# The maximum pass of a two-batch attention layer with k_hi alone, as two 64-row matmuls side by side

## The chip, the cores and the metric

The kernel runs on one core of a Trainium2 chip, as one launch. The metric is device time in microseconds (us), the median of several runs. The engines are named as in the profile: PE is TensorE's matmuls, PEld its weight loads, DVE is VectorE, ACT is ScalarE, POOL is GpSimd and SP is SyncE, which issues all transfers here.

## The reference, cut to what matters

The input is a picture of 2 x 64 x 48 positions with 512 channels. It is group-normalised, passed through an attention layer with 8 heads and a relative position bias, and added to itself.

```python
x_flat = x.reshape(b, s, d)                      # s = 64 * 48 = 3072 positions
qkv = x_flat @ w_qkv                             # 512 -> 3 * 512
q, k, v = (qkv[0], qkv[1], qkv[2])               # [2, 8 heads, 3072, 64]
attn = jnp.einsum('bhqd,bhkd->bhqk', q, k) * 64 ** -0.5
attn = attn + _rel_bias(rel_row_tab, rel_col_tab, h, w)[None]
attn = jax.nn.softmax(attn, axis=-1)
out = jnp.einsum('bhqk,bhkd->bhqd', attn, v)
out = transpose(out).reshape(b, s, d) @ w_out
return x + out
```

What the softmax subtracts from a row of scores before the exponential cancels in its quotient; it only has to lie near the row's maximum.

## The kernel before

**Three stages.** First the input is normalised and multiplied by `w_qkv`, and q, k and v go to scratch tensors in DRAM. Then comes the attention, 16 heads one after another (2 pictures x 8). Then the output is multiplied by `w_out`. q and k are stored in two parts each, `hi` (rounded to the type of the one-pass float32 matmul, "fp32r") and `lo` (the rest), as `[head, hi or lo, 64, 3072]`.

**A group.** Each head has 3072 queries, worked on in six groups `g` of 512 (`NG = 6`). A group takes 12 steps `s` (`NP = 12`). In step `s` TensorE computes the transposed scores of 256 keys against the 512 queries into one slot of PSUM (`score_pair`: for each half of 128 keys two matmuls of 256 columns, L579, and one of 512, L583), ACT takes their exponential (L733), and one step later TensorE multiplies the exponentials by v (`products`, L596). The products are in full float32, with 64 columns of the array each: the two matmuls of a pair stand on the two column halves, and each appears in the profile as two instructions.

**The maximum pass.** Before a group's scores can be taken, the largest score of each of its queries is needed, since it goes into the scores as one more row of the contraction. So while group `g` is worked on, the maxima of group `g+1` are computed in 12 units (`NU = 12`: four tiles of 128 queries, three column blocks of 1024 keys). In `max_unit` TensorE computes a unit's scores without the bias as two matmuls of 512 columns into the two banks of a slot (L549). The contraction has 128 rows: `q_hi` stands twice, on partitions 0 to 63 and 64 to 127, and `k_mov` holds k_hi above k_lo. DVE adds the bias table and takes the maximum in one instruction (L1008), and after the third unit of a tile a short reduction (L1014). `max_rows` (L558), in step 11, turns the 512 maxima into a row; it waits for all 12 units.

**The order on TensorE** is written out: in each step the scores, then the units that `UNIT_STEP` gives to the step, then the products of the step before.

```python
UNIT_STEP = [0, 1, 1, 3, 3, 4, 5, 6, 6, 8, 8, 9]
FILLS = [f for s in range(NP) for f in [("S", s)] + [("M", u) for u in range(NU) if UNIT_STEP[u] == s]]
NSLOT = 3
```

So steps 0, 4, 5 and 9 have one unit, steps 1, 3, 6 and 8 have two, and steps 2, 7, 10 and 11 have none. Scores and units share three slots of two PSUM banks in the order of `FILLS`; a slot is filled again when ACT (scores) or DVE (units) has read it. Two more small steps, `row_sums` (L604) and `broadcast` (L611, one matmul with 64 columns of the array and 512 moving columns, as two instructions), finish the group before.

**The other engines.** DVE also adds exponentials (L1028), merges sums (L1035, L1037), and makes bias rows in steps 10 and 11 of every group but `g = 1` (`low_rows`, L987). POOL adds exponentials (L840) and builds bias tables (L803) and row sums (L816) for coming groups and heads. ACT also copies bias rows into `k_rows` (L719).

**Transfers.** SP loads per head `k_mov` (three transfers of 1024 keys, `load_k`, L356, for the next head when the units that read the old ones are filled), `k_st` (the same, for the scores), v and the tables; per group `q_hi`, `q_rows`, and two copies of k_hi into `k_rows` (`copy_k_hi`, L377), which come from `k_mov` in SBUF and so wait for it.

Of the kernel before, what the change touches and what calls it, by code (L numbers as in the profile page):

```python
# [34 lines left out]
F32 = mybir.dt.float32  # L35
F32R = mybir.dt.float32r
# [6 lines left out]
HEADS, D = 8, 64  # L43
S = IMG_H * IMG_W
NIT = B * HEADS
CB = 16
NCB = IMG_W // CB
TR = 128 // CB
NA = IMG_H // TR
KU = S // NCB  # L50
GT = 4
GQ = GT * 128
NG = S // GQ
# [4 lines left out]
NQB = GQ // (QB * CB)  # L58
# [51 lines left out]
def attention_kernel(nc, xT, w_qkv, w_out, row_win, col_win, row_rows, col_rows, col_less, neg_lo,  # L110
                     onehots, ident_in, avg_in, outT):
    with ExitStack() as ctx:
        def sb(name, shape, dt=F32, stack=ctx):
            return stack.enter_context(nc.sbuf_tensor(name, shape, dt))

        def sem(name):
            return ctx.enter_context(nc.semaphore(name))

        q_dram = nc.dram_tensor("q_scratch", [NIT, 2, D, S], F32).ap()
        k_dram = nc.dram_tensor("k_scratch", [NIT, 2, D, S], F32).ap()  # L120
# [20 lines left out]
        with ExitStack() as two:  # L141

            bias = sb("bias", [128, NCB, NCB, UR * CB], BF16, two)

            rows = sb("rows", [128, ND, WR * CB], F32R, two)
            rows_sum = sb("rows_sum", [128, WR * CB], F32, two)
            k_mov = sb("k_mov", [128, S], F32R, two)
            k_st = sb("k_st", [128, S], F32R, two)
            k_rows = sb("k_rows", [128, 2, NQB, S], F32R, two)
            q_hi = sb("q_hi", [128, 3, GQ], F32R, two)  # L150
            q_rows = sb("q_rows", [128, 2, GQ], F32R, two)
            v_sb = sb("v_sb", [128, S // 128, D], F32, two)
            pT = sb("pT", [128, PT, 2, GQ], F32, two)
            junk = sb("junk", [128, NCB, KU], BF16, two)
            acc_d = sb("acc_d", [128, 2, GQ], F32, two)
            acc_p = sb("acc_p", [128, 2, GQ], F32, two)
            acc = sb("acc", [128, GQ], F32, two)
            diag = sb("diag", [128, GT, 128], F32, two)
            ident_r = sb("ident_r", [128, 128], F32R, two)
            ones = sb("ones", [128, D], F32, two)  # L160
            row_t = sb("row_t", [128, UR], F32, two)
            col_t = sb("col_t", [128, NCB, NCB, CB], F32, two)
            rrow_t = sb("rrow_t", [128, WR], F32, two)
            rcol_t = sb("rcol_t", [128, ND, CB], F32, two)
            rless_t = sb("rless_t", [128, ND, CB], F32, two)
            neg_lo_t = sb("neg_lo_t", [128, 1], F32, two)
            o_sum = sb("o_sum", [D, GQ], F32, two)
            o_out = sb("o_out", [D, GQ], F32, two)
            maxes = sb("maxes", [128, 2, GT, NCB], F32, two)
            neg_max = sb("neg_max", [128, 2, GT], F32R, two)  # L170
            inv_t = sb("inv_t", [128, GT], F32, two)
# [15 lines left out]
        ps_slot = [ps[:, 2 * i:2 * i + 2, :] for i in range(NSLOT)]  # L187
# [32 lines left out]
        k_mov_in = [sem(f"k_mov_in{c}") for c in range(NCB)]  # L220
        k_st_in = [sem(f"k_st_in{c}") for c in range(NCB)]
        k_rows_in = [sem(f"k_rows_in{k}") for k in range(2)]
# [41 lines left out]
        def wait(eng, s, value):  # L264

            if not (isinstance(value, int) and value <= 0):
                eng.wait_ge(s, value)
# [26 lines left out]
        def after(it, g):  # L294
            return (it, g + 1) if g + 1 < NG else (it + 1, 0)

        def before(it, g):
            return (it, g - 1) if g > 0 else (it - 1, NG - 1)
# [16 lines left out]
        def _(sp):  # L315
# [35 lines left out]
                sp.wait_ge(v_stored[s], VST0 + 16 * B * NTT)  # L351
            sp.wait_ge(proj_done, PROJ0 + NM * B * NTT)

            def load_k(tensor, done, it, c):

                sp.dma_start(tensor[:, c * KU:(c + 1) * KU].bitcast(F32),  # L356
                             k_dram[it, :, :, c * KU:(c + 1) * KU].rearrange("l d n -> (l d) n")
                             ).then_inc(done[c], 16)

            def load_v(it, c):  # L360
                n = NA * 128
                sp.dma_start(v_sb[:, c * NA:(c + 1) * NA, :],
                             v_dram[it, c * n:(c + 1) * n, :].rearrange("(j p) d -> p j d", p=128)
                             ).then_inc(v_in[c], 16)

            def load_q_hi(it, g):
                for half in range(2):
                    sp.dma_start(q_hi[half * D:(half + 1) * D, g % 3].bitcast(F32),
                                 q_dram[it, 0, :, g * GQ:(g + 1) * GQ]).then_inc(q_hi_in[g % 3], 16)

            def load_q_lo(it, g):
                sp.dma_start(q_rows[0:D, g % 2].bitcast(F32),
                             q_dram[it, 1, :, g * GQ:(g + 1) * GQ]).then_inc(q_lo_in[g % 2], 16)

            def copy_k_hi(it, g):
                for qb in range(NQB):
                    sp.dma_start(k_rows[0:D, g % 2, qb].bitcast(F32), k_mov[0:D].bitcast(F32)  # L377
                                 ).then_inc(k_rows_in[g % 2], 16)

            def load_bias_tables(it):  # L380
                sp.dma_start(row_t[:], row_win[it]).then_inc(bias_in, 16)
                sp.dma_start(col_t[:], col_win[it]).then_inc(bias_in, 16)

            def load_row_tables(it):
                sp.dma_start(rrow_t[:], row_rows[it]).then_inc(rows_in, 16)
                sp.dma_start(rcol_t[:], col_rows[it]).then_inc(rows_in, 16)
                sp.dma_start(rless_t[:], col_less[it]).then_inc(rows_in, 16)
# [5 lines left out]
            load_bias_tables(0)  # L393
            load_q_hi(0, 0)
            for c in range(NCB):
                load_k(k_mov, k_mov_in, 0, c)
            load_row_tables(0)
            load_q_lo(0, 0)
            load_q_hi(0, 1)
            for c in range(NCB):  # L400
                load_k(k_st, k_st_in, 0, c)
            for c in range(NCB):
                sp.wait_ge(k_mov_in[c], 16)
            copy_k_hi(0, 0)
            for c in range(NCB):
                load_v(0, c)
# [1 line left out]
            def head(it, first, last):  # L408
                for g in range(NG):
                    G = it * NG + g  # L410
                    wait(sp, pair_filled, NP * G)
                    if g + 1 < NG or not last:
                        load_q_lo(*after(it, g))
                        if g + 1 == NG:
                            for c in range(NCB):
                                sp.wait_ge(k_mov_in[c], 16 * (it + 2))
                        copy_k_hi(*after(it, g))
                    if g + 2 < NG or not last:
                        load_q_hi(*after(*after(it, g)))
                    if g == 1 and not last:  # L420
                        sp.wait_ge(rows_summed, ND * (it + 1))
                        load_row_tables(it + 1)
                        sp.wait_ge(bias_ready, NCB * NCB * (it + 1))
                        load_bias_tables(it + 1)
                    if g == NG - 2 and not last:
                        sp.wait_ge(k_rows_in[1], 16 * NQB * NG // 2 * (it + 1))
                        for c in range(NCB):

                            sp.wait_ge(unit_filled, NU * (G + 2) - NCB + c + 1)
                            load_k(k_mov, k_mov_in, it + 1, c)  # L430
                    if not (first and g == 0):
                        sp.wait_ge(o_scaled, G)
                        pit, pg = before(it, g)
                        sp.dma_start(o_dram[pit, :, pg * GQ:(pg + 1) * GQ], o_out[:]).then_inc(o_stored, 16)
                    if g == NG - 1 and not last:
                        for c in range(NCB):

                            sp.wait_ge(pair_filled, NP * G + NP // NCB * (c + 1))
                            load_k(k_st, k_st_in, it + 1, c)
                            sp.wait_ge(pair_used, NP * G + NP // NCB * (c + 1))  # L440
                            load_v(it + 1, c)

# [41 lines left out]
        def _(pe):  # L484
# [56 lines left out]
            def max_unit(it, g, u, slot):  # L541

                t, c = u // NCB, u % NCB
                if u == 0:
                    pe.wait_ge(q_hi_in[g % 3], 32 * (NG // 3 * it + g // 3 + 1))
                if g == 0 and t == 0:
                    pe.wait_ge(k_mov_in[c], 16 * (it + 1))
                for half in range(2):
                    mm = nc.tensor.matmul(  # L549
                        ps_slot[slot][:, half, :], q_hi[:, g % 3, t * 128:(t + 1) * 128],  # L550
                        k_mov[:, c * KU + half * 512:c * KU + (half + 1) * 512], start=True, stop=True)
                mm.then_inc(unit_filled, 1)

            def max_rows(it, g):
# [625 lines left out]
```

## Time and the profile before

| | |
|---|---|
| time, median of 3 runs | 3994.82 us (3993.27 to 3995.57) |
| profiled execution, first to last instruction | 3992.8 us |
| mean granted TensorE clock | 0.988 of full speed |
| PE busy | 3779.2 us, 95% of the span |
| DVE / ACT / POOL busy | 2984.6 us (75%) / 2183.2 us (55%) / 2234.8 us (56%) |

The trace is one execution. Its span is the time between its first and its last instruction, and it is the only time that the profile gives for that execution; the median of the runs lies 2.0 us above it. PE's busy time counts pipelined matmuls whose ends are modelled: two matmuls that follow each other overlap in it, so the distance between starts tells more than the durations. "Idle before" an instruction is the time in which its engine had nothing to do, with what ended it.

### The profile page before, as it was taken

How to read it: one execution, taken by the hardware profiler on the slowest of the kernel's cores; microseconds unless marked ns; L12 is line 12 of the kernel's file. 1: busy time of each engine (PE TensorE's matmuls, PEld its weight loads, DVE VectorE, ACT ScalarE, POOL GpSimd, SP SyncE). 2: the span in 40 equal slices, each digit the busy share in tenths (PEclk: the TensorE clock that was granted, in tenths of full speed). 3: DMA queues.
4: the chain of work that ended last, by engine and by line, in shares of the span. 5: the costliest groups of instructions: out<-in, count | busy, mean ns of one | idle time of the engine just before them, and what ended most of it. 6: DMA issues, size and time to landing. Idle time of an engine off the chain costs nothing.

```text
span 3992.8 us, 55345 instructions
## 1 busy us (share of the span) xinstructions
PE 3779.2 (95%) x17480; PEld 2177.4 (55%) x17480; DVE 2984.6 (75%) x4107; ACT 2183.2 (55%) x2180; POOL 2234.8 (56%) x1109
## 2 busy tenths in 40 slices
PE   5999699999999999999999999999999999999979
PEld 4888455555555555555555555555555555555557
DVE  6222478887878788888788888888787878788734
ACT  2222266665666556566666566666566666666521
POOL 0000356676766676667666666666666767676420
PEclk9999799999999999999999999999999999999989
DMA  6656623333332324242334243333333332333246
GB/s 224 166 161 163 165 46 83 86 80 91 77 85 69 90 63 107 64 105 58 91 67 104 65 104 66 89 68 89 74 78 91 80 90 68 84 74 93 61 143 248
DMA packets 221552, 390.12 MB, mean 98 GB/s; under 512 B 124640, under 2 KB 126944, under 8 KB 207968
## 3 DMA queue, kind: packets, MB, share of 16 engines
q1 hardware_dynamic: 221280, 386.54, 38.6%
q8 instruction: 165, 2.70, 0.3%
q14 instruction: 107, 0.88, 0.1%
HBM read 147.39 MB, written 88.08 MB: 59 GB/s over the span
## 4 chain that ended last, share of the span: by engine, by line
PE 80%; issue 9%; DVE 9%; DMA 1%; POOL 0%; ACT 0%; DVEq 0%; SPq 0%; POOLq 0%; ACTq 0%
PE ps L596 23%; PE ps L579 15%; PE ps L549 12%; PE ps L583 11%; PE ps L523 10%; DVE junk L1008 4%; PE ps L665 3%; PE ps L604 2%; DVE acc_d L1028 2%; PE ps L611 2%; DVE rows L987 2%; PE ps L558 1%; DMA v_stage<-in_w_qkv 1%; POOL bias L803 0%; DVE maxes L1008 0%
## 5 line engine op out<-in xcount | busy, mean ns | idle before, releaser
L733 ACT ACTIVATE pT<-ps 128x1024 f32<-128x1024 f32 x1152 | 1181.9, 1026 | 1154.8 <-PE ps L583 1149.4
L1008 DVE CUSTOM_DVE_ANT_0 junk<-ps,bias 128x1024 bf16<-128x1024 f32 x1152 | 1377.6, 1221 | 505.5 <-PE ps L549 500.8
L840 POOL TENSOR_TENSOR acc_p<-acc_p,pT 128x1024 f32<-128x1024 f32 x384 | 985.8, 2567 | 672.8 <-ACT pT L733 672.8
L579 PEld LDWEIGHTS ps<-q_rows,k_rows 127*128 127x128 f32 x4608 | 785.0, 190 | 867.9 <-issue 622.1
L596 PE MATMUL ps<-pT,v_sb 128*64 128x512 f32 x4608 | 1245.5, 619 | 0.6 <-DVE o_sum L1046 0.4
L579 PE MATMUL ps<-q_rows,k_rows 127*128 127x256 f32 x4608 | 1036.1, 306 | 34.6 <-issue 34.4
L583 PE MATMUL ps<-q_hi,k_st 128*128 128x512 f32 x2304 | 911.6, 396 | 0.0
L549 PE MATMUL ps<-k_mov,q_hi 128*128 128x512 f32 x2304 | 677.3, 399 | 52.0 <-DVE maxes L1008 39.8
L719 ACT ACTIVATE k_rows<-rows 64x1024 fp32r<-64x1024 f32 x576 | 608.1, 1056 | 30.5 <-DVE rows L987 16.4
L1028 DVE TENSOR_TENSOR acc_d<-acc_d,pT 128x1024 f32<-128x1024 f32 x384 | 589.5, 1535 | 39.4 <-ACT pT L733 34.3
L803 POOL TENSOR_TENSOR bias<-row_t,col_t 128x1920 bf16<-128x1920 f32 x144 | 539.4, 3747 | 4.7 <-DMA col_t<-in_col_win 4.3
L549 PEld LDWEIGHTS ps<-k_mov,q_hi 128*128 128x128 f32 x2304 | 432.9, 190 | 140.1 <-DVE maxes L1008 65.0
L840 POOL TENSOR_TENSOR acc_p<-pT 128x1024 f32<-128x1024 f32 x96 | 227.9, 2374 | 441.6 <-ACT pT L733 441.6
L583 PEld LDWEIGHTS ps<-q_hi,k_st 128*128 128x128 f32 x2304 | 434.4, 189 | 0.0
L596 PEld LDWEIGHTS ps<-pT,v_sb 128*64 128x64 f32 x4608 | 228.0, 135 | 373.8 <-issue 355.2
L987 DVE SCALAR_TENSOR_TENSOR rows<-rows,neg_lo_t,rows_sum 64x896 fp32r<-64x896 f32 x156 | 323.4, 2074 | 20.6 <-ACT rows L745 16.6
L816 POOL TENSOR_TENSOR rows_sum<-rrow_t,rcol_t 128x1792 f32<-128x1792 f32 x78 | 253.3, 3247 | 3.5 <-POOL rcol_t L824 2.3
L796 POOL MEMSET ones<- 128x64 f32 x1 | 0.2, 152 | 448.1 <-DMA v_scratch<-v_stage 448.1
L849 POOL TENSOR_SCALAR diag<-ident,inv_t 128x128 f32<-128x128 f32 x384 | 226.7, 608 | 31.9 <-DVE inv_t L1041 31.2
L964 DVE SCALAR_TENSOR_TENSOR qk_stage<-ps,qk_stage 128x512 fp32r<-128x512 f32 x96 | 65.1, 690 | 147.4 <-ACT qk_stage L695 147.4
L523 PE MATMUL ps<-x_hi,w_hi 128*128 128x512 f32 x384 | 150.6, 392 | 8.2 <-DVE x_lo L953 7.9
L695 ACT ACTIVATE qk_stage<-ps 128x512 fp32r<-128x512 f32 x96 | 57.2, 596 | 178.3 <-PE ps L523 174.4
(74 smaller groups left out, 2751.1 us busy)
## 6 DMA issues: line engine op xcount, KB each, us to landing
k_rows<-k_mov SPq DMA_DIRECT2D x192, 768.0 KB, 9.2
q_scratch<-qk_stage SPq DMA_DIRECT2D x96, 256.0 KB, 3.8
k_scratch<-qk_stage SPq DMA_DIRECT2D x96, 256.0 KB, 3.2
q_hi<-q_scratch SPq DMA_DIRECT2D x192, 128.0 KB, 8.3
k_mov<-k_scratch SPq DMA_DIRECT2D x48, 512.0 KB, 3.9
k_st<-k_scratch SPq DMA_DIRECT2D x48, 512.0 KB, 4.2
x_sb<-in_xT SPq DMA_DIRECT2D x8, 1536.0 KB, 11.3
v_scratch<-v_stage SPq DMA_DIRECT2D x48, 256.0 KB, 2.6
```

The lines of the kernel that those rows point to most:

```text
L523: mm = nc.tensor.matmul(bank, lhs, rhs, start=(k == 0), stop=(k == len(steps) - 1))
L549: mm = nc.tensor.matmul(ps_slot[slot][:, half, :], q_hi[:, g % 3, t * 128:(t + 1) * 128], k_mov[:, c * KU + half * 512:c * KU + (half + 1) ...
L579: nc.tensor.matmul(bank[:, qb * n:(qb + 1) * n], k_rows[0:KB, g % 2, qb, j * 128:(j + 1) * 128], q_rows[0:KB, g % 2, qb * n:(qb + 1) * n], ...
L583: mm = nc.tensor.matmul(bank, k_st[:, j * 128:(j + 1) * 128], q_hi[:, g % 3, :], start=False, stop=True, skip_group_check=True)
L596: mm = nc.tensor.matmul(ps_o[h * D:(h + 1) * D, :], v_sb[:, 2 * s + h, :], pT[:, s % PT, h, :], start=(s == 0), stop=(s == NP - 1))
L719: nc.scalar.activation(k_rows[D:128, g % 2, qb, c * KU:(c + 1) * KU], rows[D:128, c - g // 2 + NCB - 1, first_row * CB:first_row * CB + KU ...
L733: nc.scalar.activation(pT[:, s % PT], ps_slot[slot], ACT.Exp).then_inc(exp_done, 1)
L803: nc.gpsimd.tensor_tensor(bias[:, cb, kb, :].rearrange("p (u j) -> p u j", j=CB), row_t[:].unsqueeze(2).to_broadcast([128, UR, CB]), col_t ...
L840: nc.gpsimd.tensor_tensor(acc_p[:], src, pT[:, s % PT], ALU.add).then_inc(pool_added, 1)
L987: nc.vector.scalar_tensor_tensor(out=r, in0=r.bitcast(F32), scalar=neg_lo_t[D:128], in1=sums[D:128, at], op0=ALU.mult, op1=ALU.add).then_i ...
L1008: nc.vector.tensor_tensor_reduce(out=junk[:, c, :], in0=ps_slot[slot].rearrange("p a n -> p (a n)"), in1=bias[:, cb, c, row:row + KU], sca ...
L1028: nc.vector.tensor_tensor(acc_d[:], src, pT[:, s % PT], ALU.add).then_inc(dve_added, 1)
```

## The change

The maximum pass uses k_hi alone. `k_mov` is half as wide: of each block of 1024 keys the first 512 stand on partitions 0 to 63 and the last 512 on partitions 64 to 127. The two matmuls of a unit contract over 64 rows each, one on the upper and one on the lower half of the array, each into a bank of its own. The copies of k_hi into `k_rows` come from DRAM, and SP's waits for `k_mov` go.

```diff
-            k_mov = sb("k_mov", [128, S], F32R, two)
+            k_mov = sb("k_mov", [128, S // 2], F32R, two)
...
+            def load_k_mov(it, c):
+                for half in range(2):
+                    at = c * KU + half * 512
+                    sp.dma_start(k_mov[half * D:(half + 1) * D, c * 512:(c + 1) * 512].bitcast(F32),
+                                 k_dram[it, 0, :, at:at + 512]).then_inc(k_mov_in[c], 16)
...
             def copy_k_hi(it, g):
                 for qb in range(NQB):
-                    sp.dma_start(k_rows[0:D, g % 2, qb].bitcast(F32), k_mov[0:D].bitcast(F32)
-                                 ).then_inc(k_rows_in[g % 2], 16)
+                    sp.dma_start(k_rows[0:D, g % 2, qb].bitcast(F32), k_dram[it, 0]).then_inc(k_rows_in[g % 2], 16)
...
             for c in range(NCB):
-                load_k(k_st, k_st_in, 0, c)
-            for c in range(NCB):
-                sp.wait_ge(k_mov_in[c], 16)
+                load_k_st(0, c)
             copy_k_hi(0, 0)
...
                         load_q_lo(*after(it, g))
-                        if g + 1 == NG:
-                            for c in range(NCB):
-                                sp.wait_ge(k_mov_in[c], 16 * (it + 2))
                         copy_k_hi(*after(it, g))
...
                     if g == NG - 2 and not last:
-                        sp.wait_ge(k_rows_in[1], 16 * NQB * NG // 2 * (it + 1))
                         for c in range(NCB):
 
                             sp.wait_ge(unit_filled, NU * (G + 2) - NCB + c + 1)
-                            load_k(k_mov, k_mov_in, it + 1, c)
+                            load_k_mov(it + 1, c)
...
                 if g == 0 and t == 0:
-                    pe.wait_ge(k_mov_in[c], 16 * (it + 1))
+                    pe.wait_ge(k_mov_in[c], 32 * (it + 1))
                 for half in range(2):
+                    rows_of = slice(half * D, (half + 1) * D)
                     mm = nc.tensor.matmul(
-                        ps_slot[slot][:, half, :], q_hi[:, g % 3, t * 128:(t + 1) * 128],
-                        k_mov[:, c * KU + half * 512:c * KU + (half + 1) * 512], start=True, stop=True)
+                        ps_slot[slot][:, half, :], q_hi[rows_of, g % 3, t * 128:(t + 1) * 128],
+                        k_mov[rows_of, c * 512:(c + 1) * 512], start=True, stop=True)
                 mm.then_inc(unit_filled, 1)
```

`load_k_st` is the old `load_k` for `k_st`, unchanged.

## Rows read from the trace of the kernel before

**Rows 1.** Page, busy time, share and instructions of each engine.

```profile
PE 3779.2 (95%) x17480; PEld 2177.4 (55%) x17480; DVE 2984.6 (75%) x4107; ACT 2183.2 (55%) x2180; POOL 2234.8 (56%) x1109
```

**Rows 2.** Busy time by stage: length, PE, PEld, DVE, ACT, POOL, clock, DMA share, GB/s.

```profile
491.00:3798.00 3307.00, 3201.09 (x14989) 1716.46 (x14990) 2722.36 (x3761) 2016.30 (x1978) 2178.04 (x1079) 1.00 0.34 80
```

**Rows 3.** Timeline of PE in a middle group: start, duration, instruction.

```profile
2003.18 0.39 PE L583 MATMUL ps<-q_hi,k_st 128*128 128x512 f32 x1
2003.41 0.40 PE L579 MATMUL ps<-q_rows,k_rows 127*128 127x256 f32 x2
2003.65 0.39 PE L583 MATMUL ps<-q_hi,k_st 128*128 128x512 f32 x1
2003.97 1.08 PE L596 MATMUL ps<-pT,v_sb 128*64 128x512 f32 x4
2004.98 0.50 PE L579 MATMUL ps<-q_rows,k_rows 127*128 127x256 f32 x2
2005.32 0.40 PE L583 MATMUL ps<-q_hi,k_st 128*128 128x512 f32 x1
...
2006.02 1.09 PE L549 MATMUL ps<-k_mov,q_hi 128*128 128x512 f32 x4
2007.04 1.08 PE L596 MATMUL ps<-pT,v_sb 128*64 128x512 f32 x4
...
2010.00 0.63 PE L549 MATMUL ps<-k_mov,q_hi 128*128 128x512 f32 x2
2010.56 1.08 PE L596 MATMUL ps<-pT,v_sb 128*64 128x512 f32 x4
...
2016.23 1.08 PE L596 MATMUL ps<-pT,v_sb 128*64 128x512 f32 x4
2017.14 1.02 PE L611 MATMUL ps<-diag,ones 128*64 128x512 f32 x2
2018.10 0.51 PE L579 MATMUL ps<-q_rows,k_rows 127*128 127x256 f32 x2
```

**Rows 4.** Timeline of all engines, weight loads (PEld) and the matmuls they serve.

```profile
2155.08 0.14 PEld L611 LDWEIGHTS ps<-diag,ones 128*64 128x64 f32 x1 [0.29 <-issue]
...
2157.16 0.20 PEld L596 LDWEIGHTS ps<-pT,v_sb 128*64 128x64 f32 x4 [0.25 <-issue]
...
2158.99 0.88 PEld L549 LDWEIGHTS ps<-k_mov,q_hi 128*128 128x128 f32 x4
...
2159.22 1.08 PE L549 MATMUL ps<-k_mov,q_hi 128*128 128x512 f32 x4
```

**Rows 5.** Timeline of PE: max_rows and a unit, with idle time before.

```profile
2062.85 0.66 PE L558 MATMUL ps<-ident_r,neg_max 128*128 128x128 f32 x4 [1.22 <-DVE neg_max L1014]
2070.40 0.73 PE L549 MATMUL ps<-k_mov,q_hi 128*128 128x512 f32 x2 [0.67 <-DVE maxes L1008]
...
2132.50 0.66 PE L558 MATMUL ps<-ident_r,neg_max 128*128 128x128 f32 x4
...
2166.00 0.66 PE L558 MATMUL ps<-ident_r,neg_max 128*128 128x128 f32 x4
```

**Rows 6.** Waits over the whole span: total us, times, longest.

```profile
DVE junk L1008 <- PE ps L549: 500.8, 385, 22.7
...
PE ps L558 <- DVE neg_max L1014: 51.7, 47, 11.0
...
PE ps L549 <- DVE maxes L1008: 39.8, 49, 6.6
```

**Rows 7.** Timeline of DVE and of POOL ahead of one of these waits.

```profile
2057.85 3.61 DVE L1028 TENSOR_TENSOR acc_d<-acc_d,pT 128x1024 f32<-128x1024 f32 x1
...
2056.91 3.48 POOL L803 TENSOR_TENSOR bias<-row_t,col_t 128x1920 bf16<-128x1920 f32 x1
```

**Rows 8.** Timeline of SP, then the page's DMA issues: count, KB, median landing.

```profile
2135.00 1.92 SPq L377 DMA_DIRECT2D k_rows<-k_mov  x2
...
k_rows<-k_mov SPq DMA_DIRECT2D x192, 768.0 KB, 9.2
```

More of the change, by code:

```diff
@@ L352, in _, with load_k_st @@
             sp.wait_ge(proj_done, PROJ0 + NM * B * NTT)
-            def load_k(tensor, done, it, c):
-                sp.dma_start(tensor[:, c * KU:(c + 1) * KU].bitcast(F32),
+            def load_k_st(it, c):
+                sp.dma_start(k_st[:, c * KU:(c + 1) * KU].bitcast(F32),
                              k_dram[it, :, :, c * KU:(c + 1) * KU].rearrange("l d n -> (l d) n")
-                             ).then_inc(done[c], 16)
+                             ).then_inc(k_st_in[c], 16)
+            def load_k_mov(it, c):
[3 more added lines that the diff above has]
+                                 k_dram[it, 0, :, at:at + 512]).then_inc(k_mov_in[c], 16)
             def load_v(it, c):
@@ L395, in _ @@
             for c in range(NCB):
-                load_k(k_mov, k_mov_in, 0, c)
+                load_k_mov(0, c)
             load_row_tables(0)
@@ L438, in head @@
                             sp.wait_ge(pair_filled, NP * G + NP // NCB * (c + 1))
-                            load_k(k_st, k_st_in, it + 1, c)
+                            load_k_st(it + 1, c)
                             sp.wait_ge(pair_used, NP * G + NP // NCB * (c + 1))
```

## The prediction

> **What bounds the kernel now.** I read the page's busy times first: PE is busy 95% of the span, DVE 75% [rows 1]. A share over the whole span mixes three stages, so the busy times by stage come next. The change touches only the attention, whose 3307 us hold PE at full clock (1.00), busy 97%, and DVE 82% [rows 2]. In this stage there are 96 groups and 95 intervals from one group's `max_rows` to the next, so an interval takes 3307/95 = 34.8 us on average, of which DVE is busy 28.7.
>
> Then the timeline of PE. An interval with no wait in it, from 2132.50 to 2166.00, takes 33.50 us [rows 5]; that is PE's own pace. Where an interval is longer, PE waited, nearly always for DVE and at two places: at `max_rows` in step 11 (51.7 us in 47 waits), and at a slot for a unit, the second of step 1 (39.8 us in 49) [rows 6]. Some 91 us in all, about three waits of each kind per head. DVE in turn waits 500.8 us for units [rows 6]. So PE sets the pace in most of a group, and DVE around the change of groups. A matmul saved counts in full in steps 1 to 7 and little where DVE's lateness decides.
>
> **What PE pays per block of units.** I take the distance between starts, not the durations [rows 3].
> - A matmul of 512 columns holds the array for 0.23 us (2003.18 to 2003.41), so a unit of two costs 0.46: a block of two units lasts 1.02 (2006.02 to 2007.04), a block of one 0.56 (2010.00 to 2010.56), and the difference is 0.46.
> - What a block has beyond its matmuls is 0.10. The scores show the same where products follow directly: 0.32 from the last score matmul to the products (2003.65 to 2003.97) instead of 0.23. So going over from the whole array to the column halves costs 0.09.
> - Going back costs more. Products followed by another matmul of the same shape last 0.91 (2016.23 to 2017.14), followed by scores 1.01 (2003.97 to 2004.98): 0.10. And the first scores after it take 0.34 (2004.98 to 2005.32) where the same two take 0.24 within a run (2003.41 to 2003.65): another 0.10, a weight load of 128 columns that could not be made ahead. Within a run it is made ahead: the units' loads begin at 2158.99 and their matmuls at 2159.22 [rows 4].
>
> **Do two half-array matmuls run at the same time?** No row of before has a matmul on 64 rows. The nearest are the products on the two column halves: two matmuls, four instructions, take 0.91 us (2016.23 to 2017.14), and `broadcast`, one matmul of the same size on one half, two instructions, takes 0.96 with the way back (2017.14 to 2018.10) [rows 3], so 0.86 without. The second half is almost free. Their four weight loads take 0.20 us together, one alone 0.14 [rows 4], so loads for different halves overlap as well, and the second pair is loaded while the first pair's matmuls run. I take the row halves to do the same: the two matmuls of a unit cost 0.24 (0.23 and 0.01 for a later start).
>
> The Trainium skill ("TensorE: Matmul & The Clock Gate", Part 3) says that matmuls on different row groups run side by side, with 3.07 times the speed measured for four; no row here shows it.
>
> **The cost of going over.** Before, scores and units share one shape. After, the array goes from whole to row halves ahead of every block of units. I price this like the way back from the column halves, 0.09 (the lower of the two measured) for the change and 0.10 for the exposed load, both halves' loads together. Bounds: nothing, if rows of the array can be handed over without a break, and 0.29, if the two loads follow each other. I take 0.19, since both changes of shape in the rows cost about that. The way out of a block, row halves to column halves, takes the place of whole to column halves; I keep its 0.09.
>
> A block of one unit then takes 0.19 + 0.24 + 0.09 = 0.52 instead of 0.56: 0.04 saved. A block of two takes 0.52 + 0.24 = 0.76 instead of 1.02: 0.26 saved. With four blocks of each kind a group saves 4 x 0.30 = 1.20 us, and 95 intervals save 114. The first group's units are paced by the bias tables and save nothing.
>
> **What DVE takes back.** At 47 `max_rows` waits the chain behind DVE hangs on POOL: an addition on DVE lasts 3.61 us while POOL builds a bias table from 2056.91 on [rows 7], and POOL follows the exponentials of step 7. What PE saves in steps 8 and 9 (0.26 + 0.04) turns into a longer wait: 47 x 0.30 = 14. At 49 unit waits the saving of step 0 (0.04) goes the same way, and step 1 saves the last unit's 0.23 instead of 0.26: 49 x 0.07 = 3. No new wait need appear: DVE has 28.7 us of work in an interval that PE alone would now do in 32.3. So 114 - 17 = 97 us.
>
> **The other edits cost nothing on the path.** `k_mov` loads become six issues of a quarter of the bytes; half the bytes in all. SP loses waits and gets three more issues per head, at a place where it waits for units anyway. The copies into `k_rows` now read DRAM: they are issued a group ahead (2135.00 for scores after 2166) and landed in 9.2 us before [rows 8]; even three times that is covered. If that cover failed, the first scores of each group would wait. k_lo's part is left out of the maximum alone, so the value subtracted from a row shifts a little, and cancels.
>
> The sum against the profiled execution: 3992.8 - 97 = 3895.8. The median of the runs lies 2.0 above that span, so 3898.
>
> **The rivals.**
> - *The shape change is cheaper* (17%). If neither drain nor load shows, a block takes 0.33 or 0.57: 0.23 and 0.45 saved, 95 x 2.72 = 258. The waits take back 47 x 0.68 + 49 x 0.45 = 54, which leaves 204 and 3791. With half of it gone some 158, so 3837. For it: both shapes use all 128 output columns, so only the rows' grouping changes. Against: every change of shape in the rows costs.
> - *The loads are dearer* (17%). If the loads of the two halves follow each other (0.20), one unit takes 0.62 (0.06 lost) and two 0.86 (0.16 saved): 0.40 a group, 38 in all, 33 after the waits, so 3962. If instead the second unit's loads can't be made while the first unit's matmuls run, a block of two takes 0.86 and one 0.52: 0.80 a group, 76, less 9 for the waits, so 3928. Against both: in the products all four loads are done 0.20 us after the start, within the first matmuls [rows 4]. The Trainium skill ("TensorE: Matmul & The Clock Gate", Part 3) says that a weight load overlaps matmuls in flight only on other row groups, which is the second of these cases; the units' loads at 2158.99, under a score matmul on the same rows, speak against it.
> - *The halves don't run together* (14%), the case on the other side. Row halves write the same 128 partitions, in two banks, at once; column halves, all that the rows show, write different partitions. If the matmuls follow each other, a block keeps its 0.46 a unit and gets 0.18 for the change: 8 x 0.18 = 1.44 a group, 137. The waits for DVE swallow 0.36 at each of the 96, 35 in all, so 102 slower: 4097. It decides from the point where a pair takes more than 0.46 less the change (8 x 0.19 over 12 units, 0.13): 0.33 us.
> - *DVE is the bound already* (2%): the saving of PE turns into waits. DVE waits 500.8 us for units [rows 6], against it.
>
> **How the numbers follow.** My case has a chance of 50%, at 3898, and by itself 3875 to 3925 (the change 0.03 us dearer or cheaper, on 760 blocks). With the rivals the range runs from the cheap end, 3785, to the dear end, 3965; beyond it lies the case without overlap. A measurement of this kernel can tell about 0.2%, 8 us, from no change. Faster: 50 + 17 + 16 = 83%; within 8 us 3%; slower 14%.
>
> **What would show it.** In the profile after, the two matmuls of a unit start within some 0.01 us of each other, on 64 rows; their loads start together, after the last score matmul. Blocks last 0.52 and 0.76. An interval without waits lasts 32.3 instead of 33.5. Waits at `max_rows` grow by 0.3 each, DVE's idle time before units shrinks by about 100, ACT and POOL keep their busy times. The forecast is wrong if the second matmul of a unit starts 0.2 us after the first, if blocks of one unit grow, if the granted clock in this stage leaves 1.00, or if the first scores of a group wait for `k_rows`.

## The result, and the profile after

The changed kernel takes 3929.16 us (median of 4 runs, 3928.02 to 3930.23) against 3994.12 for the kernel before: a ratio of 0.9836, 95% interval 0.9822 to 0.985. That is 65 us less, where 97 were forecast. The profiled execution spans 3928.4 us, 64.4 less than before.

The two halves do run together. Timeline of PE in a middle group of the changed kernel, against [rows 3]:

```profile
2001.14 0.39 PE L583 MATMUL ps<-q_hi,k_st 128*128 128x512 f32 x1
2001.46 0.50 PE L549 MATMUL ps<-k_mov,q_hi 64*128 64x512 f32 x2
2001.89 1.08 PE L596 MATMUL ps<-pT,v_sb 128*64 128x512 f32 x4
...
2003.72 0.39 PE L583 MATMUL ps<-q_hi,k_st 128*128 128x512 f32 x1
2004.04 0.73 PE L549 MATMUL ps<-k_mov,q_hi 64*128 64x512 f32 x4
2004.70 1.08 PE L596 MATMUL ps<-pT,v_sb 128*64 128x512 f32 x4
```

A block of one unit now goes from 2001.46 to 2001.89, a block of two from 2004.04 to 2004.70. The second unit adds 0.23 us, half of the 0.46 before. From the last score matmul to the block it takes 0.32 instead of the 0.23 of a run: the 0.09 for the change of shape. With it a block costs 0.52 or 0.75, where 0.52 and 0.76 were forecast and 0.56 and 1.02 stood before. The weight loads, in the timeline of PEld:

```profile
2001.46 0.19 PEld L549 LDWEIGHTS ps<-k_mov,q_hi 64*128 64x128 f32 x2 [0.25 <-issue]
...
2004.04 0.30 PEld L549 LDWEIGHTS ps<-k_mov,q_hi 64*128 64x128 f32 x4 [0.25 <-issue]
```

The loads of a unit run side by side (0.19 us for two) and begin only with the block, not under the scores: the exposed load. The four of a block of two are done 0.30 us after its start, the second pair under the first pair's matmuls.

An interval without waits, as [rows 5]:

```profile
2304.18 0.66 PE L558 MATMUL ps<-ident_r,neg_max 128*128 128x128 f32 x4
...
2336.45 0.66 PE L558 MATMUL ps<-ident_r,neg_max 128*128 128x128 f32 x4
```

It lasts 32.27 us instead of 33.50. Times 95 this makes 117, so PE's own work shrank as forecast, and more than the kernel did. The rest is in the waits, which answer to [rows 6]:

```profile
DVE junk L1008 <- PE ps L549: 436.0, 399, 21.5
...
PE ps L558 <- DVE neg_max L1014: 79.3, 47, 11.4
...
PE ps L549 <- DVE maxes L1008: 40.7, 45, 7.0
...
PE ps L579 <- issue: 35.4, 14, 8.5
```

The waits at `max_rows` grew from 51.7 to 79.3 us, still 47 of them. The last line holds one stop of 8.5 us in the first group, and the stops of the loop over the heads: it has 13 turns, and at each PE stands for 1.8 to 2.3 us ahead of the first scores. At the two changes of heads outside the loop there is no such stop. [rows 6] leave this line out; in the kernel before it reads:

```profile
PE ps L579 <- issue: 34.4, 14, 8.5
```

A stop at the second unit of step 1, in the timeline of PE:

```profile
2038.17 0.49 PE L549 MATMUL ps<-k_mov,q_hi 64*128 64x512 f32 x2
2039.41 0.50 PE L549 MATMUL ps<-k_mov,q_hi 64*128 64x512 f32 x2 [0.74 <-DVE maxes L1008]
2040.00 1.08 PE L596 MATMUL ps<-pT,v_sb 128*64 128x512 f32 x4
```

And by stage, as [rows 2]:

```profile
491.00:3734.00 3243.00, 3106.94 (x14994) 1537.93 (x14995) 2731.34 (x3762) 2015.49 (x1979) 2262.43 (x1079) 0.99 0.34 78
```

The granted clock of the attention is 0.99 instead of 1.00. In the trace's record of it 16 stretches at half clock (1.2 instead of 2.4 GHz) begin in this stage, against 3 before. Nine of these falls lie at a change of heads (before, all three) and seven after a wait of 1.8 to 2.2 us at `max_rows`. One of them by windows, just before and in it:

```profile
1930.00:1931.90 1.90, 0.09 (x1) 0.10 (x1) 0.64 (x1) 0.00 (x0) 1.87 (x1) 0.96 0.72 257
1931.90:1935.30 3.40, 3.40 (x10) 1.95 (x12) 0.54 (x1) 1.02 (x1) 3.40 (x2) 0.52 0.02 7
```

Before the fall PE has done 0.09 us of work in 1.9: it waits there for the head's loop to come round. An interval with a turn of the loop in it takes 37.3 us with such a fall and 35.7 without (medians of 9 and 4).

### The profile page after: what moved, and what is told of

Read it like the earlier page. It is cut to its first block, busy times and chain, and to the rows that moved or that the text cites. A ratio compares the mean times of both kernels' runs of the same rounds, so it can differ in the third digit from the quotient of the medians.

```text
span 3928.4 us, 55600 instructions
## 1 busy us (share of the span) xinstructions
PE 3680.3 (94%) x17480; PEld 1995.5 (51%) x17480; DVE 2992.7 (76%) x4107; ACT 2182.1 (56%) x2180; POOL 2318.9 (59%) x1109
## 4 chain that ended last, share of the span: by engine, by line
PE 79%; issue 10%; DVE 9%; ACT 1%; DMA 1%; POOL 0%; DVEq 0%; SPq 0%; POOLq 0%; ACTq 0%
PE ps L596 24%; PE ps L579 16%; PE ps L583 11%; PE ps L522 10%; PE ps L549 8%; DVE junk L1008 4%; PE ps L665 3%; PE ps L604 2%; PE ps L611 2%; DVE rows L987 2%; DVE acc_d L1028 2%; ACT pT L733 1%; PE ps L558 1%; DVE o_sum L1046 1%; DMA v_stage<-in_w_qkv 1%
## 5 line engine op out<-in xcount | busy, mean ns | idle before, releaser
L840 POOL TENSOR_TENSOR acc_p<-acc_p,pT 128x1024 f32<-128x1024 f32 x384 | 1006.7, 2622 | 528.6 <-ACT pT L733 523.5
L1028 DVE TENSOR_TENSOR acc_d<-acc_d,pT 128x1024 f32<-128x1024 f32 x384 | 613.3, 1597 | 34.2 <-ACT pT L733 29.1
L549 PE MATMUL ps<-k_mov,q_hi 64*128 64x512 f32 x2304 | 489.5, 470 | 54.2 <-DVE maxes L1008 40.7
L840 POOL TENSOR_TENSOR acc_p<-pT 128x1024 f32<-128x1024 f32 x96 | 241.2, 2512 | 434.4 <-ACT pT L733 434.4
L549 PEld LDWEIGHTS ps<-k_mov,q_hi 64*128 64x128 f32 x2304 | 191.1, 186 | 262.0 <-issue 199.3
L987 DVE SCALAR_TENSOR_TENSOR rows<-rows,neg_lo_t,rows_sum 64x896 fp32r<-64x896 f32 x156 | 308.6, 1979 | 13.8 <-ACT rows L745 9.8
L849 POOL TENSOR_SCALAR diag<-ident,inv_t 128x128 f32<-128x128 f32 x384 | 283.1, 756 | 34.4 <-DVE inv_t L1041 34.4
```

The source lines that it names most:

```text
L549: mm = nc.tensor.matmul(ps_slot[slot][:, half, :], q_hi[rows_of, g % 3, t * 128:(t + 1) * 128], k_mov[rows_of, c * 512:(c + 1) * 512], sta ...
L840: nc.gpsimd.tensor_tensor(acc_p[:], src, pT[:, s % PT], ALU.add).then_inc(pool_added, 1)
L987: nc.vector.scalar_tensor_tensor(out=r, in0=r.bitcast(F32), scalar=neg_lo_t[D:128], in1=sums[D:128, at], op0=ALU.mult, op1=ALU.add).then_i ...
L1028: nc.vector.tensor_tensor(acc_d[:], src, pT[:, s % PT], ALU.add).then_inc(dve_added, 1)
```

## The experiments

Each ratio is against runs of the kernel before on the same chip, with its 95% interval. Counts of falls are from one profiled execution of each kernel.

**Both matmuls on one half.** The change without its point: k_hi alone on 64 rows, but a unit's two matmuls stand on the same rows.

```diff
-                        ps_slot[slot][:, half, :], q_hi[rows_of, g % 3, t * 128:(t + 1) * 128],
-                        k_mov[rows_of, c * 512:(c + 1) * 512], start=True, stop=True)
+                        ps_slot[slot][:, half, :], q_hi[0:D, g % 3, t * 128:(t + 1) * 128],
+                        k_mov[0:D, at:at + 512], start=True, stop=True)
```

`k_mov` is loaded to match, 1024 columns to a block on partitions 0 to 63.

> k_hi alone on 64 rows, as in the change, but both matmuls of a unit stand on the upper row half, so they cannot run beside each other. If the gain comes from the two halves running together (theory): a pair takes 0.46 us again, each block of units pays the change of shape on top (0.09 and 0.10), and the time is about 4095 us, 100 over the kernel before, with blocks of 0.65 and 1.11 us from the first unit matmul to the products. If the gain comes from fewer rows to load or from less data (rival): about 3930, as with the change.

4119.76 us (4094.19 to 4131.88), ratio 1.0302 (1.0258 to 1.0345). Timeline of PE:

```profile
2002.64 1.20 PE L547 MATMUL ps<-k_mov,q_hi 64*128 64x512 f32 x4
2003.77 1.08 PE L594 MATMUL ps<-pT,v_sb 128*64 128x512 f32 x4
...
2005.93 0.73 PE L547 MATMUL ps<-k_mov,q_hi 64*128 64x512 f32 x2
2006.59 1.08 PE L594 MATMUL ps<-pT,v_sb 128*64 128x512 f32 x4
```

Blocks of 0.66 and 1.13 us, as the theory had them: a second unit costs 0.47 again, and the change of shape is paid on top. An interval without waits lasts 35.05 us, 1.55 more than before. The time lies 25 us above what was expected; the profiled execution has six stretches at half clock at the heads, and their intervals are some 26 us longer in all than the others of their kind. Everything that the change gains comes from the halves running together; 64 rows by themselves are a loss.

**The transfers alone.** The kernel before with the copies into `k_rows` from DRAM (`k_dram[it, 0]` in place of `k_mov[0:D]`) and without SP's waits for `k_mov`.

> The kernel before, with only the transfers of the change: the copies into k_rows come from DRAM and SP's waits for k_mov go; the matmuls stay at 128 rows. Theory: these transfers are covered, so the time is that of before, 3994 us within 8. Rival: part of the gain, or of what is missing, comes from the transfers: then over 8 us to either side.

3994.77 us, ratio 0.9999 (0.999 to 1.0009). The copies land in 9.0 us instead of 9.2. These transfers cost and bring nothing. The smaller loads of `k_mov` were not tested by themselves.

**Where the waits at `max_rows` come from.** Timeline of POOL in the changed kernel, in a group 2, up to such a wait:

```profile
2013.11 3.38 POOL L849 TENSOR_SCALAR diag<-ident,inv_t 128x128 f32<-128x128 f32 x4 [0.33 <-DVE inv_t L1041]
2016.57 2.38 POOL L840 TENSOR_TENSOR acc_p<-acc_p,pT 128x1024 f32<-128x1024 f32 x1
2018.90 0.36 POOL L824 TENSOR_TENSOR rcol_t<-rcol_t,rless_t 128x80 f32<-128x80 f32 x1
2019.43 3.24 POOL L816 TENSOR_TENSOR rows_sum<-rrow_t,rcol_t 128x1792 f32<-128x1792 f32 x1 [0.17 <-POOL rcol_t L824]
2022.79 3.21 POOL L840 TENSOR_TENSOR acc_p<-acc_p,pT 128x1024 f32<-128x1024 f32 x1
2025.94 3.47 POOL L803 TENSOR_TENSOR bias<-row_t,col_t 128x1920 bf16<-128x1920 f32 x1
```

and of DVE and PE at its end:

```profile
2026.58 3.91 DVE L1028 TENSOR_TENSOR acc_d<-acc_d,pT 128x1024 f32<-128x1024 f32 x1
...
2031.88 0.66 PE L558 MATMUL ps<-ident_r,neg_max 128*128 128x128 f32 x4 [1.80 <-DVE neg_max L1014]
```

From the diagonals of step 5 on POOL has no pause of 0.2 us or more. In the same group before, it waited 1.66 us for ACT ahead of the first of these additions and 0.40 ahead of the second, and its diagonals were shorter:

```profile
2043.50 2.35 POOL L849 TENSOR_SCALAR diag<-ident,inv_t 128x128 f32<-128x128 f32 x4 [0.31 <-DVE inv_t L1041]
2047.51 2.39 POOL L840 TENSOR_TENSOR acc_p<-acc_p,pT 128x1024 f32<-128x1024 f32 x1 [1.66 <-ACT pT L733]
...
2054.02 2.94 POOL L840 TENSOR_TENSOR acc_p<-acc_p,pT 128x1024 f32<-128x1024 f32 x1 [0.40 <-ACT pT L733]
```

Groups 0 and 3, with the other two thirds of the waits, are not quite like this: there POOL still waits for the exponentials of step 7 ahead of its second addition. In a group 3 of the kernel before, and of the changed one:

```profile
2089.74 2.41 POOL L840 TENSOR_TENSOR acc_p<-acc_p,pT 128x1024 f32<-128x1024 f32 x1 [0.92 <-ACT pT L733]
...
2058.09 2.68 POOL L840 TENSOR_TENSOR acc_p<-acc_p,pT 128x1024 f32<-128x1024 f32 x1 [0.64 <-ACT pT L733]
```

In the group 2 of the changed kernel, DVE's addition at 2026.58 takes 3.91 us instead of the usual 1.23: POOL's build of the bias table runs until 2029.41, and the addition ends 1.08 later. The Trainium skill ("SBUF — State Buffer", Terms) says that DVE and GpSimd share a pair of SBUF ports, held for a whole instruction by one of them; these rows agree. Only after this addition come the last unit, its reduction and `max_rows`, 1.80 us late. Two moves of POOL's builds test it. The first puts them two steps later:

```diff
-    (0, 1): ("E", 2, 0, 0), (0, 6): ("R", 0, 0), (0, 8): ("E", 2, 1, 0),
+    (0, 1): ("E", 2, 0, 0), (0, 6): ("R", 0, 0), (0, 10): ("E", 2, 1, 0),
```

and so for groups 2 and 3, in the changed kernel and in the kernel before.

> The changed kernel with POOL's second bias build of groups 0, 2 and 3 moved from step 8 to step 10, behind the addition of step 9. Theory: some 38 us of the expected gain went into longer waits at max_rows, because POOL works from step 4 to step 9 without a pause and DVE's addition of step 9 stands behind the build of step 8. Then the waits of PE at max_rows (79 us) fall below 30 and the time to about 3870 to 3890. Rival: DVE itself has too much work by step 11; then the waits stay over 60 us and the time within 10 us of 3929.

> The same move of POOL's builds in the kernel before. Theory: its waits at max_rows (52 us) have the same cause, though POOL still pauses there; they fall to about 11 (the first one of all), and the time to about 3955. Rival (DVE's own work): within 10 us of 3994.

They took 4052.03 us (ratio 1.014, 1.0123 to 1.0157) and 4135.85 (1.035, 1.0333 to 1.0367): both slower, against both theories' times. PE's waits in the first:

```profile
PE ps L549 <- DVE maxes L1008: 159.0, 54, 7.1
...
PE ps L558 <- DVE neg_max L1014: 11.4, 1, 11.4
```

The waits at `max_rows` are gone but for the first, and the interval of group 2 lasts 32.27 us, PE's own pace. So the build of step 8 is their cause. But in step 10 it holds up DVE's next addition and, behind it, the bias rows of step 11:

```profile
2091.52 4.38 DVE L1028 TENSOR_TENSOR acc_d<-acc_d,pT 128x1024 f32<-128x1024 f32 x1
```

The first unit of the next group comes later than it ever did: the waits for units go from 41 to 159 us, and at nearly each of them in groups 1, 3 and 4 the clock falls (46 of the 53 stretches at half clock). The kernel before behaves the same way: its waits at `max_rows` fall to the 11.0 of the first one, as expected, but it has 45 stretches at half clock. The second move takes the builds out of the way, into the one group that has no bias rows:

```diff
-    (0, 1): ("E", 2, 0, 0), (0, 6): ("R", 0, 0), (0, 8): ("E", 2, 1, 0),
-    (1, 1): ("E", 2, 2, 0),
-    (2, 1): ("E", 0, 0, 1), (2, 6): ("R", 4, 1), (2, 8): ("E", 0, 1, 1),
-    (3, 1): ("E", 0, 2, 1), (3, 6): ("R", 3, 1), (3, 8): ("E", 1, 0, 1),
+    (0, 1): ("E", 2, 0, 0), (0, 6): ("R", 0, 0),
+    (1, 1): ("E", 2, 1, 0), (1, 6): ("E", 2, 2, 0), (1, 8): ("E", 0, 0, 1), (1, 10): ("E", 0, 1, 1),
+    (2, 1): ("E", 0, 2, 1), (2, 6): ("R", 4, 1),
+    (3, 1): ("E", 1, 0, 1), (3, 6): ("R", 3, 1),
```

> The changed kernel with POOL's three second bias builds moved out of groups 0, 2 and 3 into group 1, the only group without bias rows (its steps 6, 8 and 10), in the same order of builds. Theory (POOL's chain from step 4 to step 9 sets the waits at max_rows): the intervals of groups 0, 2 and 3 lose these waits, the one of group 1 gets one; waits of PE at max_rows fall from 79 to about 40 us, low-clock stretches get fewer, and the time is 3875 to 3900. Rival (DVE's own work): waits as before, 3929 within 10; or they turn up again at the units, as when the builds went to step 10.

3874.62 us (3870.82 to 3881.8), ratio 0.9703 (0.9686 to 0.9719), 55 us below the change. PE's waits:

```profile
PE ps L558 <- DVE neg_max L1014: 34.0, 16, 11.4
...
PE ps L549 <- DVE maxes L1008: 33.6, 17, 7.0
```

47 waits at `max_rows` have become 16, and the intervals of groups 3, 4 and 5 all last 32.27 us. A new stop of 2.3 us appeared in the middle of group 2, at the unit of step 4. In 15 of 16 heads the clock falls in this group, nine times at this stop and six times after the wait of 1.5 us at its `max_rows`. Timeline of DVE and PE up to the stop:

```profile
1978.04 2.55 DVE L1035 TENSOR_TENSOR acc_d<-acc_d,acc_p 128x1024 f32<-128x1024 f32 x1
...
1981.42 3.21 DVE L1028 TENSOR_TENSOR acc_d<-pT 128x1024 f32<-128x1024 f32 x1
...
1985.82 0.79 PE L549 MATMUL ps<-k_mov,q_hi 64*128 64x512 f32 x2 [2.30 <-DVE maxes L1008]
```

It has the old cause at a new place. The build that was moved to step 10 of group 1 delays POOL's build of step 1, which now runs until 1979.51, and POOL's next addition runs until 1983.55. DVE's two instructions, which take 1.23 us elsewhere, end 1.08 after each, and the maximum that frees the slot stands behind them.

**The clock at the change of heads.** The changed kernel with eight more matmuls at the end of each head but the last; their result is not used.

```diff
+                if not last:
+                    pe.wait_ge(max_row_set, NG * (it + 1) + 1)
+                    for _ in range(8):
+                        nc.tensor.matmul(ps_x, ident_r[:], q_hi[:, 0, :], start=True, stop=True)
             over_heads(pe, head)
```

> The changed kernel with eight more matmuls of 512 columns into an unused bank at the end of each head but the last, in the 2 us in which PE waits for its loop to come round; the result does not use them. Theory: the granted clock falls to half there in 9 of 15 heads (3 of 15 before) because PE stands idle, each fall costs about 1.6 us, and with PE kept busy these falls vanish: 10 to 20 us faster, 3910 to 3920, unless the extra matmuls outlast the wait. Rival: the falls at the heads have nothing to do with this wait; then they stay and the time is 3929 or a few us more.

> The changed kernel with two more matmuls at the end of each head but the last, where eight lengthened the stop by more than a microsecond. With eight, PE stood idle 1.54 us after the last of them, with none 2.0 to 2.3. If the loop comes round a fixed time after the last matmul is issued, two of them (0.47 us) lengthen the stop by nothing or 0.2 us and leave the same 1.5 us idle. Theory: the idle time without a matmul is what lets the clock fall; then the falls at the heads go from 9 to 3 or fewer and the time to 3910 to 3922. Rival: two are too few; the falls stay and the time is 3925 to 3935.

With eight: 3931.12 us, ratio 0.9839 (0.9823 to 0.9855), no faster than the change. The falls at the heads went from 9 to 1, and the granted clock of its four runs is 0.986, against 0.981 to 0.984 for the change, but the extra matmuls outlast the stop. Timeline of PE:

```profile
1931.73 2.11 PE L651 MATMUL ps<-q_hi,ident_r 128*128 128x512 f32 x8
1935.39 0.49 PE L579 MATMUL ps<-q_rows,k_rows 127*128 127x256 f32 x2 [1.54 <-issue]
```

The loop's way round passes under them only in part: PE still waits, 1.54 us here and 0.8 to 1.7 over the 13 turns. An interval with a turn and no fall takes 36.8 us instead of 35.7, which takes back what the clock gave. With two matmuls the way round is no shorter than with none:

```profile
2137.16 0.73 PE L651 MATMUL ps<-q_hi,ident_r 128*128 128x512 f32 x2
2140.25 0.79 PE L579 MATMUL ps<-q_rows,k_rows 127*128 127x256 f32 x2 [2.36 <-issue]
```

PE stands idle 2.36 us here (2.2 to 3.1 over the turns), the falls stay (8), and the time is 3946.17 us (ratio 0.9865, 0.9847 to 0.9884): the rival, and 11 us worse than it said. So the falls went where the idle time shrank to 0.8 to 1.7 us, and stayed where it was over 2. Its length alone does not decide: the kernel before stops for 1.8 to 2.4 us and has 3 falls in 13 turns.

**Fewer blocks.** The changed kernel with the units in six blocks of two, and the same with the builds in group 1.

```diff
-UNIT_STEP = [0, 1, 1, 3, 3, 4, 5, 6, 6, 8, 8, 9]
+UNIT_STEP = [1, 1, 3, 3, 5, 5, 6, 6, 8, 8, 9, 9]
```

> The changed kernel with the units in six blocks of two (steps 1, 3, 5, 6, 8 and 9) instead of four blocks of two and four of one. If going over to the row halves costs 0.19 us for each block of units, whatever its length (theory), an interval without waits gets shorter by 2 x 0.19, from 32.27 to 31.9, some 36 us in all at most; DVE gets one unit more in steps 8 and 9, so waits at max_rows grow by about a microsecond three times a head and eat most or all of it: 3900 to 3945. Rival: the cost goes by units and not by blocks; then an interval without waits stays at 32.27.

> Both edits: builds in group 1 and units in six blocks of two. Theory: with POOL out of the way the blocks' saving of 0.38 us an interval comes through in most groups: 20 to 35 us below the run with builds in group 1 alone. Rival: DVE's lateness in steps 8 and 9 takes it back: no faster than that run.

> The same two matmuls in the fastest kernel so far (builds in group 1, units in six blocks of two), whose trace shows 2 falls at the heads and 9 elsewhere. Theory: little is left to gain there, 3850 to 3862; rival: the extra matmuls lengthen the stop at 15 heads by 0.5 us or more, and it is 5 to 10 us slower.

The first takes 3924.73 us (ratio 0.9819, 0.9801 to 0.9838), the second 3859.79 (3849.31 to 3862.61; 0.9663, 0.9647 to 0.9679), the fastest here, 15 us below the builds' move alone where 20 to 35 were expected. The third, with two extra matmuls, takes 3872.56 (0.9694, 0.9678 to 0.971): slower by 13, more than its rival said, with 12 falls at the heads instead of 2. The interval without waits stayed at 32.3, though, not 31.9. In the timeline of PE and PEld of the second:

```profile
2021.05 0.73 PE L549 MATMUL ps<-k_mov,q_hi 64*128 64x512 f32 x4
2021.71 1.08 PE L596 MATMUL ps<-pT,v_sb 128*64 128x512 f32 x4
...
2023.85 1.10 PE L549 MATMUL ps<-k_mov,q_hi 64*128 64x512 f32 x4
2024.46 0.19 PEld L549 LDWEIGHTS ps<-k_mov,q_hi 64*128 64x128 f32 x2 [0.42 <-DVE maxes L1008]
2024.88 1.08 PE L596 MATMUL ps<-pT,v_sb 128*64 128x512 f32 x4
```

The block of step 8 lasts 0.66 us, that of step 9 lasts 1.03: the same work, 0.37 longer, because its second unit waits for DVE. The price by block holds (two units cost 0.66 in one block and 2 x 0.43 in two), but what two blocks fewer save, 0.40, ended in this wait. The 15 us came from elsewhere. Step 4 has no unit now, so the stop in the middle of group 2 is gone: in the two traces, which lie 23 us apart, the intervals of group 2 take 536 us in all instead of 569. Those with the start of a head take 551 instead of 560 (2 falls there instead of 7), and those of group 1 take 554 instead of 540, with a wait of 2.4 us at their end instead of 1.5.

## Why the prediction was right, and where the sum was off

The direction, the mechanism and PE's own time were right. The time lies inside the range, a third of the way back to the time before, and 4 us outside the 3875 to 3925 that my own case had. That it is also the 3928 of one rival is chance: the blocks are not those of that rival. Point by point, in us, with the measured part worked out as said:

| step | forecast | measured | from |
|---|---|---|---|
| blocks of units, 95 intervals | -114 | -117 | 95 x (33.50 - 32.27) |
| longer waits at `max_rows` | +14 | +28 | 79.3 - 51.7 |
| longer stops at a unit of step 1 | +3 | about +11 | 46 blocks, below |
| half clock | 0 | about +14 | below |
| sum | -97 | -64 | the span: -64.4 |

- **The halves run together, at 0.24 us a unit, and the change of shape costs 0.19.** Right to 0.01 us. Without the overlap the kernel is slower than before, 4119.76 against the 4097 of that rival; the rest is mostly the clock.
- **Dearer loads**, two rivals: neither. Both halves' loads overlap, and the second unit's are made under the first unit's matmuls. The Trainium skill ("TensorE: Matmul & The Clock Gate", Part 3) says that weight loads overlap matmuls in flight only on other row groups. By that rule a block of two would last 0.76 from its first matmul, an estimate from the 0.66 measured and the 0.10 of an exposed load; the trace does not agree.
- **A cheaper change of shape**: no; 0.09 and an exposed load show at each block. Its halfway case is also added up wrongly: with half of the 0.19 gone the same working gives about 150 us, not 158.
- **"What PE saves in steps 8 and 9 turns into a longer wait: 47 x 0.30."** This step failed in size: the waits grew by 0.59 each. About half of that is the 0.30 of steps 8 and 9. The other half is POOL's own work, which I took as unchanged ("ACT and POOL keep their busy times"); in the attention POOL's busy time grew by 84 us. In groups 0 and 3 POOL does follow the exponentials of step 7, but the addition on them takes 2.68 us instead of 2.41. In group 2 the diagonals take 3.38 us instead of 2.35, the pause of 0.40 us is used up, and part of what PE had saved up to step 7 went with it. POOL's instructions got longer where DVE's additions now fall beside them: 55 of the 96 sets of diagonals take 3.4 us, all with a whole addition of DVE inside them, and the kernel before has one such. The moves of the builds showed POOL as the cause of the waits.
- **"Step 1 saves the last unit's 0.23."** With the 0.09 ahead of it, the stopped block takes 1.92 us where it took 1.96: it saved 0.04. The blocks of steps 0 and 1 together save 0.31 in an interval without this stop and 0.08 with it, so 0.23 is lost, times 46 stopped blocks before (groups 1, 3 and 4), 11 us. The products there start 0.59 us after the second unit, where 0.32 is usual, because they wait for DVE's `o_sum`: DVE's lateness sets the time, and a faster unit gains next to nothing.
- **The clock** had no term. I wrote that the forecast fails if it leaves 1.00; it went to 0.99. I had also read PE's waits as "nearly always for DVE" and left out the stops at the turns of the loop, where most of the falls lie. Ten stretches at the heads (one fall counts twice in length) at 37.3 - 35.7, less the three of before at 37.8 - 36.3, and seven elsewhere at 0.4, make about 14. That idle time at the heads is what lets it fall is shown by the eight extra matmuls against the two. Why nearly the same stop brought 3 falls before and 9 after stays open.
- **DVE as the bound**, given 2%: not as a whole, since it still waits 436 us for units (65 less than before, where I expected 100 less); but PE's waits for it took 28 + 11 of the 117.

## What to carry to other kernels

Two matmuls over 64 rows of the array cost hardly more than one over 128, but each change of shape costs a fixed time, so a block should hold as many of them as the slots allow, and a pair that does not overlap is a loss. When the engine that sets the pace gets faster, look at every other engine's pauses in the same stretch, and at what its work will newly run beside: one that paused for 0.4 us was the next bound, its instructions got longer too, and the saving stopped there. And moving work out of one wait is worth little until it is known what stands behind it at the new place.

## What the runs showed of the hardware that was not expected

- A stop of PE of about 2 us, at the loop or at a wait, was often followed by a stretch at half clock, which cost 1.6 us at the start of a head: after 9 of 13 stops of 1.8 to 2.3 us at the loop in the changed kernel. With eight extra matmuls, and stops of 0.8 to 1.7 us, it was 1 of 13. Stops of 1.5 us at `max_rows`, with the builds in group 1, were followed by one in 6 of 15 heads; the 30 of 1.3 us in the changed kernel in none.
- Matmuls queued ahead of the loop's end hid little of its way round. Eight of them took 1.86 us at the two changes of heads outside the loop and lengthened an interval with a turn by 1.1; two took 0.46 and lengthened it by as much as the eight did.
- A DVE addition that began during a POOL build, row sum or addition ended 1.08 or 1.09 us after POOL's end, whenever it began: so all 124 of the changed kernel, with 3.91 us instead of 1.23 in the one shown above. POOL gave way too: its additions that began while DVE added or made bias rows ended 2.2 to 2.35 us after DVE's end, where 2.4 us is their own usual time.
